# A GRU with attention: the last turn of the loop over the second half's scores is written out behind the loop

## The chip, the cores and the metric

The kernel runs on one core of a Trainium2 chip. The metric is the device time of one launch in microseconds (us), median of three runs. Engines are named as the profile names them: PE (TensorE, with PEld for its weight loads), DVE (VectorE), ACT (ScalarE), POOL (GpSimd) and SP (SyncE, which here only issues DMAs).

## The reference

For a batch of 1024 sequences of 200 steps with 128 features each:

```
aw  = targets @ W_w.T + W_b
att = softmax(sum(aw * history, -1), axis=time)      # one weight per sequence and step
for t in range(200):                                 # h starts at zero
    u = sigmoid(xu_t + h @ hu_w.T + hu_b) * att_t
    r = sigmoid(xr_t + h @ hr_w.T + hr_b)
    g = tanh(xg_t + r * (h @ hg_w.T + hg_b))
    h = (1 - u) * h + u * g
out = concat([h, targets[:, 0]]) @ ln2_w.T + ln2_b
```

where xu, xr and xg are products of the history at step t with 128x128 weights. The scores of a sequence must be complete before its recurrence can start, because of the softmax.

## The kernel before

The batch is cut into two groups of 512 sequences, group 1 again into two halves of 256. The work has three parts.

*Scores.* They are worked out in "bodies" of 20 units. For a unit PE multiplies four blocks of data by `w_att` (`unit_a`, L561: four matmuls of 128x129 in plain fp32), and DVE forms four dot products of the results with the targets (L1026). Half 1 of group 1 takes 5 bodies, half 2 takes 5, and group 2 takes 10. The data come through four buffers (`pair_buf`, 2.6 MB each, five units), which SP reloads when DVE has used them (`free`, a wait for `a_dots`).

*Recurrence beside the scores.* While half 2 is scored, half 1 already does its first steps, one step in every ten units, on half the columns (`half_body(0, i)`); while group 2 is scored, half 2 does the same (`half_body(1, i)`). The first body of each of the two scoring stages is written out (`first_body(s)`), as it also holds the softmax of the half that has just been scored; the others are turns of a loop, whose waits compare semaphores with register values worked out by an instruction of their own.

*The state loop.* When group 2 is scored, a stretch of straight code opens both groups' recurrences (L732 and the lines after it on PE, L1159 and after on DVE). Then a loop takes the two groups by turns (`slot`, 92 turns of four slots on PE). After it, group 1 is done, and group 2 does its last 14 steps alone on halves of its columns, in straight code.

So each engine's program is a chain of loops and straight stretches. On PE and DVE they are: loop over half 1's scores (on DVE its first body is written out); `first_body(0)`; **loop over half 2's scores**; `first_body(1)`; loop over group 2's scores; opening of the states; state loop; straight end. No scheduler is at work: the order is that in which the code is written, and engines wait for each other by semaphores alone. ACT, POOL and SP have programs and loops of their own, which the diff does not touch.

Of the kernel before, what the change touches and what calls it, by code (L numbers as in the profile page):

```python
# [8 lines left out]
ENGINE = mybir.EngineType  # L9
# [8 lines left out]
def bass_attention_gru(nc, pair_a, pair_b, targ0, w_att_in, w_all, out):  # L18
# [8 lines left out]
    BODIES = (T // (2 * BODY), T // (2 * BODY), T // BODY)  # L27
# [34 lines left out]
    with ExitStack() as ctx:  # L62
# [162 lines left out]
        def x_side(s, n):  # L225
            return SIDE[(n + 1) % 2 if s == 0 else (n + 1 if n == ALONE else n) % 2]
# [317 lines left out]
        def _(pe):  # L544
# [85 lines left out]
            def update_of_history(n, q, s, cols, low, of=None):  # L630
                pe.wait_ge(xl_done, low)
                pe.wait_ge(u_done, n - 1)
                from_history(u_ps[q], XU, s, cols, True, False, of)

            def reset_of_history(n, s, cols, of=None):
                pe.wait_ge(r_done, n)
                from_history(r_ps, XR, s, cols, True, False, of)
# [65 lines left out]
            def half_body(s, i):  # L703
                late = bass.ds(pe.snap(((i * -1 + (2 ** 4 - 1 + BODIES[0])) // 2 ** 4) * (N // 2)), N // 2) if s == 1 else SIDE[0]
                for j in range(BODY):
                    z, at = j // HALF, j % HALF
                    n = i * 2 + (z - 1 if s == 0 else z - 1 + OPENED)
                    m = i * 2 + (z - 1 if s == 0 else z - 1 + ALONE)
                    cols, of = late if z == 0 else SIDE[s], x_side(s, z + 1)
                    if at == 1:  # L710
                        update_of_history(n + 1, 0, x_pre, cols, m + 1, of)
                    if at == 2:
                        pe.wait_ge(row_out, m)
                        reset_of_history(n, x_pre, cols, of)
                    if at == 3:
                        reset_of_state(0, cols, m)
                    if at == 4:
                        pre_update_of_state(cols)
                    if at == 5:
                        att_row(n, m, cols)  # L720
                        pre_candidate_of_state(n, cols)
                    if at == 8:
                        candidate_of_history(n, 0, x_pre, cols, of)
                    unit_a(s + 1, i, j)
# [2 lines left out]
            pe.wait_ge(w_lo_ready, 1)  # L727
            for s in range(2):
                first_body(s)
                with nc.Fori(1, BODIES[s + 1], engines=(ENGINE.PE,), hint_back_edge=True) as i:  # L730
                    half_body(s, i)
            update_of_history(MAIN + 1, 0, MAIN % XB, FULL, PRE)  # L732
            pe.wait_ge(row_out, PRE)
            reset_of_history(MAIN, MAIN % XB, FULL)
# [274 lines left out]
        def _(dve):  # L1009
# [21 lines left out]
            def max_of_dots(s, i, half):  # L1031
                g, ks = blocks(s)
                dve.wait_ge(a_dots, ready(s, i, half))
                nc.vector.reduce_max(part_max[:, ks, bass.ds(i * 2 + (half + g * 2 * BODIES[0]), 1)]
                                     .rearrange("p k a -> p (k a)"), dots_of(s, half % 2), AX.X).then_inc(sm_part, 1)

            def dots(s, i, j, opening=False):
                if j == 0 and not opening:
                    dve.wait_ge(a_sum, i * 2 + (2 * (FIRST[s] // BODY) - 1))
                    dve.wait_ge(sm_part, i * 2 + (2 * (FIRST[s] // BODY) - 1))  # L1040
                if j == 1 and not opening:
                    if s > 0 and isinstance(i, int):
                        max_of_dots(s - 1, BODIES[s - 1], -1)
                    else:
                        max_of_dots(s, i, -1)
                if j == HALF and not opening:
                    dve.wait_ge(a_sum, i * 2 + 2 * (FIRST[s] // BODY))
                    dve.wait_ge(sm_part, i * 2 + 2 * (FIRST[s] // BODY))
                if j == HALF + 1:
                    max_of_dots(s, i, 0)  # L1050
                unit_a(s, i, j)
# [66 lines left out]
            for j in range(BODY):  # L1118
                dots(0, 0, j, opening=True)
# [25 lines left out]
            def half_body(s, i):  # L1145
                late = bass.ds(dve.snap(((i * -1 + (2 ** 4 - 1 + BODIES[0])) // 2 ** 4) * (N // 2)), N // 2) if s == 1 else SIDE[0]
                for j in range(BODY):
                    if j % HALF == RESET_AT:
                        z = j // HALF
                        n = i * 2 + (z - 1 if s == 0 else z - 1 + OPENED)  # L1150
                        pre_reset(n, i * 2 + (z - 1 if s == 0 else z - 1 + ALONE - 1), late if z == 0 else SIDE[s])
                    dots(s + 1, i, j)

            dve.wait_ge(ident_ready, 1)
            for s in range(2):
                first_body(s)
                with nc.Fori(1, BODIES[s + 1], engines=(ENGINE.DVE,), hint_back_edge=True) as i:
                    half_body(s, i)
            max_of_dots(2, BODIES[2], -1)  # L1159
            softmax_max(2)  # L1160
            softmax_inverse(2)
# [71 lines left out]
```

## Time and profile before

| | us |
|---|---|
| median of 3 runs | 2151.76 (2151.26 to 2152.43) |
| the profiled execution, its own time | 2153.14 |
| span in the trace of that execution | 2151.3 |

The span runs from the first to the last instruction; 1.8 us of the profiled execution's own time lie around it. PE is busy for 2090.6 us of the span, DVE for 1770.8, ACT for 1289.0 and POOL for 1111.7. The scores and what runs beside them fill the span up to about 507 us, the opening of the states the next 13 us, the state loop the time up to about 2067 us, and the straight end the rest.

### The profile page before, as it was taken

The page shows a single profiled execution, that of the slowest core. Times are in us where ns is not written, and L with a number is a line of the kernel's source. Part 1 is how long each engine was busy: PE and PEld are TensorE (multiplying, and loading weights), DVE is VectorE, ACT ScalarE, POOL GpSimd, SP SyncE. Part 2 cuts the span into 40 slices and gives each one's busy share as a digit, 9 for nine tenths or more (in the row PEclk, how much of TensorE's full clock was granted, in tenths as well). Part 3 has the DMA queues.
Part 4 walks back from the last instruction along what each step waited for, and adds up shares of the span by engine and source line. Part 5 has one row for each costly group of instructions (what it writes and reads, how often), then busy time and mean ns, then how long its engine had stood idle before and what let it go on. Part 6 is the DMA issues. An engine that isn't in the chain of part 4 may idle for free.

```text
span 2151.3 us, 39047 instructions
## 1 busy us (share of the span) xinstructions
PE 2090.6 (97%) x10984; PEld 1749.6 (81%) x10984; DVE 1770.8 (82%) x5284; ACT 1289.0 (60%) x2270; POOL 1111.7 (52%) x977
## 2 busy tenths in 40 slices
PE   6889999999999999999999999999999999999998
PEld 6779899998777777777777777777777777777787
DVE  7989999998777777777877778777787777877787
ACT  1012222225777777777777777777777777777776
POOL 0013323334556665566655666556665566655654
PEclk9999999999999999999999999999999999999999
DMA  9999999998343234234323423432342334234220
GB/s 402 430 428 429 427 407 429 429 428 309 132 157 112 100 132 157 97 122 142 126 97 126 167 97 117 135 138 97 122 168 100 109 133 148 97 122 155 74 94 16
DMA packets 101184, 414.68 MB, mean 193 GB/s; under 512 B 5264, under 2 KB 53008, under 8 KB 79904
## 3 DMA queue, kind: packets, MB, share of 16 engines
q1 hardware_dynamic: 101152, 414.31, 50.2%
q8 instruction: 13, 0.21, 0.0%
q14 instruction: 19, 0.16, 0.0%
HBM read 412.95 MB, written 1.34 MB: 193 GB/s over the span
## 4 chain that ended last, share of the span: by engine, by line
PE 82%; DMA 10%; DVE 5%; issue 2%; ACT 1%; POOL 0%; DVEq 0%; SPq 0%; POOLq 0%; ACTq 0%
DMA pair_buf<-in_pair_a 5%; DMA pair_buf<-in_pair_b 5%; PE xg_ps L599 5%; PE xg_ps L601 4%; PE xg_ps L600 4%; PE r_ps L609 4%; PE r_ps L605 4%; PE r_ps L599 4%; PE r_ps L600 4%; PE u_ps L600 4%; PE u_ps L599 4%; PE u_ps L601 4%; PE r_ps L606 4%; PE u_ps L605 4%; PE u_ps L609 4%; PE r_ps L601 4%
## 5 line engine op out<-in xcount | busy, mean ns | idle before, releaser
L432 POOL TENSOR_TENSOR x_lo<-pair_buf,x_hi 128x512 fp32r<-128x512 f32 (+1 forms) x394 | 496.6, 1260 | 613.3 <-ACT x_hi L861 613.3
L475 POOL TENSOR_TENSOR ua<-u,att_all 128x512 f32<-128x512 f32 (+1 forms) x399 | 500.3, 1254 | 42.1 <-ACT u L852 41.5
L843 ACT ACTIVATE xg_ps<-xg_ps,w_nat 128x512 f32<-128x512 f32 (+1 forms) x399 | 258.1, 647 | 363.9 <-PE xg_ps L601 363.8
L1075 DVE SCALAR_TENSOR_TENSOR keep<-ua,h_ps 128x512 f32<-128x512 f32 (+1 forms) x398 | 266.2, 669 | 230.1 <-POOL ua L475 227.7
L852 ACT ACTIVATE u<-u_ps,gate_bias 128x512 f32<-128x512 f32 (+1 forms) x428 | 282.5, 660 | 92.4 <-PE u_ps L609 92.4
L1096 DVE TENSOR_TENSOR h_lo<-h_ps,h_hi 128x512 fp32r<-128x512 f32 (+1 forms) x397 | 267.6, 674 | 83.7 <-ACT h_hi L857 77.8
L847 ACT ACTIVATE r<-r_ps,gate_bias 128x512 f32<-128x512 f32 (+1 forms) x428 | 282.2, 659 | 88.1 <-PE r_ps L609 70.1
L1091 DVE SCALAR_TENSOR_TENSOR xg_ps<-hg_ps,w_nat,r 128x512 f32<-128x512 f32 (+1 forms) x399 | 291.3, 730 | 1.5 <-PE xg_ps L627 0.8
L1085 DVE TENSOR_TENSOR h_ps<-xg_ps,keep 128x512 f32<-128x512 f32 (+1 forms) x396 | 269.8, 681 | 13.5
L1080 DVE TENSOR_TENSOR xg_ps<-ua,xg_ps 128x512 f32<-128x512 f32 (+1 forms) x399 | 267.7, 671 | 6.1 <-ACT xg_ps L843 5.7
L1026 DVE CUSTOM_DVE_ANT_0 prod_junk<-h_ps,pair_buf 128x128 f32<-128x128 f32 x800 | 236.6, 353 | 21.1 <-PE h_ps L561 20.1
L561 PE MATMUL h_ps<-w_att,pair_buf 128*128 128x129 f32 x1600 | 221.8, 282 | 31.4 <-DMA pair_buf<-in_pair_a 22.8
L861 ACT ACTIVATE x_hi<-pair_buf 128x512 fp32r<-128x512 f32 (+1 forms) x394 | 239.7, 608 | 2.3 <-issue 2.3
L561 PEld LDWEIGHTS h_ps<-w_att,pair_buf 128*128 128x128 f32 x1600 | 199.2, 193 | 38.9 <-DVE s_dots L1026 21.0
L857 ACT ACTIVATE h_hi<-h_ps 128x512 fp32r<-128x512 f32 (+1 forms) x397 | 228.1, 575 | 0.5 <-DVE h_ps L1169 0.4
L599 PE MATMUL xg_ps<-x_hi,w_lo 128*128 128x512 f32 (+1 forms) x428 | 170.2, 398 | 5.4 <-DVE xg_ps L1091 4.1
L600 PE MATMUL u_ps<-x_hi,w_hi 128*128 128x512 f32 (+1 forms) x428 | 162.9, 380 | 3.6 <-issue 3.6
L605 PE MATMUL r_ps<-h_hi,w_hi 128*128 128x512 f32 (+2 forms) x425 | 164.5, 387 | 1.9 <-ACT h_hi L857 1.8
L599 PE MATMUL r_ps<-x_hi,w_lo 128*128 128x512 f32 (+1 forms) x428 | 165.5, 387 | 0.0
L599 PE MATMUL u_ps<-x_hi,w_lo 128*128 128x512 f32 (+1 forms) x428 | 165.3, 386 | 0.0
L605 PE MATMUL u_ps<-h_hi,w_hi 128*128 128x512 f32 (+2 forms) x425 | 163.9, 386 | 0.0
L600 PE MATMUL r_ps<-x_hi,w_hi 128*128 128x512 f32 (+1 forms) x428 | 162.9, 381 | 0.0
(112 smaller groups left out, 4389.0 us busy)
## 6 DMA issues: line engine op xcount, KB each, us to landing
pair_buf<-in_pair_a SPq DMA_DIRECT2D x40, 2560.0 KB, 17.6
att_all<-att_dram SPq DMA_DIRECT2D x76, 1280.0 KB, 8.4
pair_buf<-in_pair_b SPq DMA_DIRECT2D x30, 2560.0 KB, 16.9
pair_buf<-in_pair_b SPq DMA_DIRECT2D x40, 1280.0 KB, 9.5
pair_buf<-in_pair_a SPq DMA_DIRECT2D x38, 640.0 KB, 5.2
pair_buf<-in_pair_a SPq DMA_DIRECT2D x36, 512.0 KB, 4.5
pair_buf<-in_pair_b SPq DMA_DIRECT2D x10, 1536.0 KB, 14.5
pair_buf<-in_pair_b SPq DMA_DIRECT2D x10, 1024.0 KB, 16.5
```

The costliest lines, as they stand in the source:

```text
L432: nc.gpsimd.tensor_tensor(x_lo[s][:, cols], x[:, cols], x_hi[s][:, cols].bitcast(F32), ALU.subtract)\
L475: nc.gpsimd.tensor_tensor(ua_sb[q][:, cols], u_sb[q][:, cols], att_bc[g][:, c, since(g, t) % TC, cols], ALU.mult)\
L561: last = nc.tensor.matmul(v[:, k * VC:k * VC + P + 1], x, w_att[:, :], start=True, stop=True, skip_group_check=True)
L599: nc.tensor.matmul(dst[:, cols], lo(w), x_hi[s][:, of], start=start, stop=False, skip_group_check=True)
L600: nc.tensor.matmul(dst[:, cols], hi(w), x_hi[s][:, of], start=False, stop=False, skip_group_check=True)
L605: nc.tensor.matmul(dst[:, cols], hi(w), h_hi[g][:, cols], start=start, stop=False, skip_group_check=True)
L847: nc.scalar.activation(r_sb[q][:, cols], r_ps[:, cols], ACT.Sigmoid, bias=gate_bias[:, 1:2])\
L852: nc.scalar.activation(u_sb[q][:, cols], u_ps[bank_of][:, cols], ACT.Sigmoid, bias=gate_bias[:, 0:1])\
L1080: nc.vector.tensor_tensor(xg_ps[q][:, cols], ua_sb[q][:, cols], xg_ps[q][:, cols], ALU.mult)\
L1085: nc.vector.tensor_tensor(dst[:, cols], xg_ps[q][:, cols], keep_sb[q][:, cols], ALU.subtract)\
L1091: nc.vector.scalar_tensor_tensor(out=xg_ps[q][:, cols], in0=hg_ps[:, cols], scalar=bias(B_HG), in1=r_sb[q][:, cols], op0=ALU.add, op1=ALU. ...
L1096: nc.vector.tensor_tensor(h_lo[g][:, cols], h_ps[g][:, cols], h_hi[g][:, cols].bitcast(F32), ALU.subtract).then_inc(hl_done, 1)
```

## The change

The loop over half 2's scores is shortened by one turn on PE and DVE (turns 1 to 3 in place of 1 to 4), and the body of that turn stands written out behind it, ahead of `first_body(1)`. The work and its order are the same. In the written-out body the waits have constants, so it has no register instructions, and the step of `max_of_dots` is told apart by its turn's number.

```
-                with nc.Fori(1, BODIES[s + 1], engines=(ENGINE.PE,), hint_back_edge=True) as i:
+                with nc.Fori(1, BODIES[s + 1] - (1 - s), engines=(ENGINE.PE,), hint_back_edge=True) as i:
                     half_body(s, i)
+                if s == 0:
+                    half_body(s, BODIES[1] - 1)
...
-                    if s > 0 and isinstance(i, int):
+                    if s > 0 and isinstance(i, int) and i == 0:
                         max_of_dots(s - 1, BODIES[s - 1], -1)
...
-                with nc.Fori(1, BODIES[s + 1], engines=(ENGINE.DVE,), hint_back_edge=True) as i:
+                with nc.Fori(1, BODIES[s + 1] - (1 - s), engines=(ENGINE.DVE,), hint_back_edge=True) as i:
                     half_body(s, i)
+                if s == 0:
+                    half_body(s, BODIES[1] - 1)
```

PE, behind the branch that closes the loop over half 2's scores. `u_ps0<-x_hi4,w_lo` is the first matmul of a gate. Before, `first_body(1)` stands there:

```order
L730 COMPARE_AND_BRANCH
L561 MATMUL h_ps0<-w_att,pair_buf0 128x129 x2
L561 MATMUL h_ps1<-w_att,pair_buf0 128x129 x2
L561 MATMUL u_ps1<-w_att,pair_buf0 128x129 x2
L561 MATMUL xg_ps1<-w_att,pair_buf0 128x129 x2
L599 MATMUL u_ps0<-x_hi4,w_lo 128x256
L600 MATMUL u_ps0<-x_hi4,w_hi 128x256
L601 MATMUL u_ps0<-x_lo4,w_hi 128x256
```

Now the written-out body stands there:

```order
L730 COMPARE_AND_BRANCH
L561 MATMUL h_ps0<-w_att,pair_buf0 128x129 x2
L561 MATMUL h_ps1<-w_att,pair_buf0 128x129 x2
L599 MATMUL u_ps0<-x_hi4,w_lo 128x256
L600 MATMUL u_ps0<-x_hi4,w_hi 128x256
L601 MATMUL u_ps0<-x_lo4,w_hi 128x256
L561 MATMUL u_ps1<-w_att,pair_buf0 128x129 x2
L561 MATMUL xg_ps1<-w_att,pair_buf0 128x129 x2
```

What follows the loop's exit is now a plain body (80 matmuls of scores, 40 of the recurrence and 10 separate waits); `first_body(1)` and all that comes after it stands that much further back in PE's program.

DVE, from the branch that closes the same loop. `neg_max<-part_max` is the softmax's maximum, the part of `first_body(1)` that a plain body has not. Before:

```order
L1157 COMPARE_AND_BRANCH
...
L1026 ISA prod_junk,s_dots0<-xg_ps1,pair_buf0 128x128
L1026 ISA s_dots0 128x1
L1057 TENSOR_REDUCE neg_max<-part_max 128x2
L1026 ISA prod_junk,s_dots0<-h_ps0,pair_buf0 128x128
```

Now, at the same place:

```order
L1159 COMPARE_AND_BRANCH
...
L1028 ISA prod_junk,s_dots0<-xg_ps1,pair_buf0 128x128
L1028 ISA s_dots0 128x1
L1028 ISA prod_junk,s_dots0<-h_ps0,pair_buf0 128x128
```

The softmax has moved one body away from the loop's exit, and DVE's later code stands 168 instructions further back.

## Rows read from the trace of the kernel before

**Rows 1.** Stretches: start:end, length; busy us of PE, PEld, DVE, ACT, POOL; clock; DMA share; GB/s.

```profile
160.00:210.00 50.00, 47.75 (x406) 46.72 (x406) 47.90 (x335) 11.61 (x32) 16.65 (x24) 1.00 1.01 430
...
260.00:285.00 25.00, 19.65 (x142) 18.32 (x142) 18.09 (x126) 7.83 (x19) 4.18 (x5) 0.93 0.96 391
285.00:310.00 25.00, 25.00 (x210) 24.44 (x209) 24.82 (x174) 6.77 (x19) 9.97 (x14) 1.00 1.01 415
310.00:360.00 50.00, 49.96 (x429) 49.20 (x427) 49.51 (x350) 11.99 (x33) 17.75 (x26) 1.00 1.00 429
```

**Rows 2.** The same view, the state loop as one stretch.

```profile
520.00:2066.00 1546.00, 1545.86 (x6621) 1228.96 (x6620) 1229.14 (x1840) 1119.73 (x1839) 935.93 (x736) 1.00 0.36 127
```

**Rows 3.** The chain that ended last, 255 to 300 us: start, us, what.

```profile
261.79 3.59 issue
...
274.37 2.53 issue
```

**Rows 4.** Timeline of PE, 256 to 273 us: start, us, line, tiles, idle before.

```profile
258.60 0.71 PE L561 MATMUL xg_ps<-w_att,pair_buf 128*128 128x129 f32 x4
...
265.38 0.39 PE L600 MATMUL u_ps<-x_hi,w_hi 128*128 128x256 f32 x1 [3.59 <-issue]
```

**Rows 5.** Timeline of DVE, 262 to 278 us.

```profile
266.37 0.35 DVE L1026 CUSTOM_DVE_ANT_0 prod_junk<-h_ps,pair_buf 128x128 f32<-128x128 f32 x1 [3.21 <-PE h_ps L561]
...
269.97 0.35 DVE L1026 CUSTOM_DVE_ANT_0 prod_junk<-h_ps,pair_buf 128x128 f32<-128x128 f32 x1 [0.86 <-PE h_ps L561]
...
276.90 0.08 DVE L1026 DVE_READ_ACCUMULATOR2_ANT s_dots<- 128x1 f32 x1 [2.53 <-issue]
```

**Rows 6.** DMA queues from 263.0 to 264.1 us: kind, packets, MB, share.

```profile
q8 instruction: 1, 0.02, 6.0%
```

**Rows 7.** The page: instruction queues over the span, and a group of matmuls.

```profile
q8 instruction: 13, 0.21, 0.0%
q14 instruction: 19, 0.16, 0.0%
...
L561 PE MATMUL h_ps<-w_att,pair_buf 128*128 128x129 f32 x1600 | 221.8, 282 | 31.4 <-DMA pair_buf<-in_pair_a 22.8
```

**Rows 8.** Timeline of PE, 140 to 152 us.

```profile
140.72 0.94 PE L561 MATMUL h_ps<-w_att,pair_buf 128*128 128x129 f32 x6 [1.02 <-issue]
```

**Rows 9.** Timeline of DVE, 145 to 149 us.

```profile
148.36 0.08 DVE L1026 DVE_READ_ACCUMULATOR2_ANT s_dots<- 128x1 f32 x1 [2.21 <-issue]
```

**Rows 10.** Timeline of all engines, 2066 to 2077 us: DVE and PE.

```profile
2074.00 0.69 DVE L1085 TENSOR_TENSOR h_fin<-xg_ps,keep 128x512 f32<-128x512 f32 x1 [0.79 <-DVE xg_ps L1080]
...
2075.15 0.39 PE L599 MATMUL xg_ps<-x_hi,w_lo 128*128 128x256 f32 x1 [1.63 <-DVE xg_ps L1091]
```

**Rows 11.** DMA queues from 2072.2 to 2072.7 us.

```profile
q14 instruction: 1, 0.01, 3.8%
```

**Rows 12.** Timeline of PE, 506 to 521 us.

```profile
506.24 0.71 PE L561 MATMUL xg_ps<-w_att,pair_buf 128*128 128x129 f32 x4
...
512.52 0.61 PE L570 MATMUL h_ps<-ident,scores 128*128 128x128 f32 x4
...
516.34 0.50 PE L609 MATMUL r_ps<-h_lo,w_hi 128*128 128x512 f32 x1 [0.65 <-DVE h_lo L1096]
```

**Rows 13.** DMA queues from 512.3 to 513.4 us.

```profile
q1 hardware_dynamic: 201, 0.41, 99.2%
q8 instruction: 1, 0.02, 5.9%
```

**Rows 14.** Timeline of DVE, 512 to 520 us.

```profile
516.20 0.69 DVE L1080 TENSOR_TENSOR xg_ps<-ua,xg_ps 128x512 f32<-128x512 f32 x1
```

**Rows 15.** A stretch at half the granted clock, in the view of rows 1.

```profile
266.70:270.10 3.40, 3.40 (x18) 3.40 (x17) 2.27 (x17) 0.84 (x2) 0.00 (x0) 0.50 1.00 419
```

**Rows 16.** Timeline of PE, 43 to 46 us.

```profile
43.39 0.71 PE L561 MATMUL u_ps<-w_att,pair_buf 128*128 128x129 f32 x4 [2.10 <-DMA pair_buf<-in_pair_a]
```

**Rows 17.** Timeline of PE, 140 to 152 us, a later row.

```profile
148.84 0.71 PE L561 MATMUL xg_ps<-w_att,pair_buf 128*128 128x129 f32 x4 [2.08 <-DVE s_dots L1026]
```

## The prediction

> **What bounds the kernel now.** I read the view of stretches first. In the state loop PE is busy for 1545.86 us of 1546 [rows 2]: what delays PE ahead of that loop or behind it is paid in full, and the change touches nothing inside it but its place in the programs. In the scoring part the DMA queue is what sets the pace: 430 GB/s from 160 to 210 us, and again 429 from 310 to 360 [rows 1]. In between, where half 2's scores end and group 2's begin, it moved only 391 and 415 GB/s. Against 430 that is 39 x 25 + 15 x 25 = 1350 KB not moved, or 3.1 us of the DMA's time, and since the scores end when the last data are in, these 3.1 us are on the path.
>
> The chain of waits says why: two pieces of it are "issue", 3.59 us from 261.79 and 2.53 us from 274.37, time in which an engine waited for nothing that the profile shows [rows 3]. The timelines place them. PE stands still for 3.59 us between two matmuls of one gate [rows 4], and DVE runs dry for 3.21 us and, while PE then works at half clock, 0.86 us more; later DVE itself stands for 2.53 us between an operation and the read of its own accumulator, which wait for nobody [rows 5]. DVE loses 3.21 + 0.86 + 2.53 = 6.6 us. The view of the DMA queues gives the cause: in the middle of PE's pause one packet of the queue for instructions passes [rows 6]. It is code being fetched.
>
> **Where code is fetched.** Over the span queue 8 carries 13 packets and 0.21 MB, so 16 KB each, queue 14 19 packets and 0.16 MB, so mostly 8 KB [rows 7]. I counted instructions in the programs' order. A plain fp32 matmul is issued twice (PE works at h_ps for scores 40 times a body, 800 times in 20 bodies, and the trace has 1600 [rows 7]), each a weight load and a matmul; the others once. PE's first pause of this kind is at 140.72, 1.02 us [rows 8]. From there to the one at 265.38 lie 280 instructions of `first_body(0)`, 452 of the loop's body and 36 behind it: 768, three times 256, and 16 KB over 256 is 64 bytes an instruction. DVE's pauses, at 148.36 (2.21 us) [rows 9] and 276.90, lie 104 + 217 + 63 = 384 apart, three times 128, as 8 KB packets would have it. So PE's code comes in blocks of 256 and DVE's in blocks of 128, and an engine pauses at the first border of a block behind a loop's exit. At other borders in straight code neither pauses. A third DVE pause fits the same count: from 276.90 on there are 110 instructions to the loop over group 2's scores, 219 in it, 22 in the opening, 23 in the state loop, 374 in all; the border at 384 is the tenth behind the state loop, `h_fin<-xg_ps,keep` (L1085). There DVE stands for 0.79 us [rows 10], with a packet of queue 14 ahead of it [rows 11].
>
> **Term 1, the exit of the loop over half 2's scores.** This exit comes one body sooner, and the distances from it to the borders are as before: 36 instructions on PE, 63 on DVE. They fall now in the written-out body, in its second unit on PE and its seventh or eighth on DVE. Both pauses stay, with the half clock behind the first. DVE again loses some 6.6 us, one body earlier, on a DMA queue that is as full. What is gained is that `first_body(1)` with its softmax no longer adds to the same delay, and that the written-out body has no register instructions. The nearest row for what a body can win is the stretch from 310 us, where DVE works 49.51 us in 50 against 47.90 when the DMA sets the pace [rows 1]: 1.6 in 50, so 0.8 us in a body of 24.4 (four buffers of 2.6 MB at 430 GB/s). Bounds are 0 and 0.8 in a body; I take 0.5 us off.
>
> **Term 2, the exit of the loop over group 2's scores.** PE's code behind the new body is 80 x 4 + 40 x 2 + 10 = 410 instructions further back, DVE's 168. On PE, before, 347 instructions of `first_body(1)` behind the border and 463 of the loop make 810; the next border, 1024, is 214 behind the exit, inside the state loop, and the block was there in time. Now it is 810 + 410 = 1220, and the next border, 1280, is 60 behind the exit. Counted out, this is the third transpose of L570, at about 512.75 in the old times [rows 12]. When can the block be there? The old kernel fetches its next block at this exit too: the packet passes in 512.3 to 513.4, beside a queue at 99.2% [rows 13], some 6 us after the loop's last unit at 506.24 [rows 12]. In the pause at 265.38 the packet is through at 264.1 and PE goes on 1.3 us later [rows 4, 6]. So the block is usable at 513.4 + 1.3 = 514.7, and PE stands for 514.7 - 512.75 = 1.95 us. It waits here for DVE's h_lo for 0.65 us anyway [rows 12], and that work does not hang on the transposes' end. Net 1.3 us, in full, since PE works without a gap from there on. From below this is bounded by the 6.8 us between the loop's last unit and the end of the pause in [rows 4]: 506.24 + 6.8 = 513.0, a pause of 0.3, covered by the 0.65. From above it is 1.95.
>
> DVE: 329 + 168 = 497 behind the pause border, the next border at 512, 15 behind the exit. That is the product L1080 at 516.20 [rows 14]. A pause of up to 2.5 us stands there, but its fetch is asked for while DVE waits, and the product needs the tanh of PE's candidate, which is itself 1.95 us late. Between 0 and 2.53 - 1.95 = 0.6 us; I take 0.
>
> **Term 3, the exit of the state loop.** DVE's border has gone from there: the next is 98 instructions behind the exit, and PE's is 34. Both blocks that hold the loop are now entered before it starts, in straight code, where in the old kernel the block behind was always fetched in time; I take them as there. DVE's 0.79 us at L1085 fall away. PE's wait of 1.63 us for the reset product behind it shrinks by as much [rows 10]: 0.8 us gained. If the block is not there, DVE pauses again later, for the 0.79 of the same row up to 2.5: bounds -0.8 and +1.7.
>
> **Sum.** -0.5 + 1.3 - 0.8 = 0.0. The profiled execution, 2153.14 us with a span of 2151.3, stays as it is, and so does the median of the runs, 2151.76, which is 1.38 lower than the profiled one. I say 2151.8.
>
> **A rule weighed.** The Trainium skill, page "Runtime: NRT & Kernel Launch", section "Instruction fetch mechanics", says that a sequencer fetches the next page while it executes the current one, in blocks of 16 KiB or 256 instructions, and that a branch out of the window forces a fetch. For PE the block agrees with 768 between pauses; for DVE 384 does not, and the packets of 8 KB decide against it. By its first half alone neither exit would pause, as the code behind an exit is the next in order.
>
> **Rivals.**
> *The new pause drags the clock down: slower.* PE's granted clock is halved from 266.7 to 270.1, right behind the pause of 3.59 [rows 15], and also behind one of 2.10 at 43.39 [rows 16]; but not behind 2.08 at 148.84 [rows 17]. A new pause of 1.95 is just at that edge. 3.4 us at 1.2 GHz in place of 2.4 cost PE 1.7 us, in a place where it has no slack: 2151.8 + 1.7 = 2153.5. It decides from a pause of about 2 us up. Chance 15%.
> *The block for the opening comes in time: slightly faster.* If the fetch takes the 6.8 us of [rows 4], term 2 is nothing: 2151.8 - 1.3 = 2150.5. Against it stands the packet at 512.3 in the old kernel. 15%.
> *Straight code is fetched ahead, also behind an exit: faster.* Then the pauses of 3.59 and 2.53 vanish with the written-out body, the 3.1 us of lost DMA time come back, and term 2 is nothing: 2151.8 - 2.6 - 1.3 = 2147.9. The first half of the skill's rule gives this; against it, the old exit's code stands straight behind it too, and paused. 5%.
> *The state loop turns dearer.* Its blocks differ: PE's loop lay over a border and now lies in one block. If each of 91 turns lost or won 0.05 us, that is 4.6 us. PE's 1545.86 of 1546 leaves nothing to win, and DVE's loop lay in one block already without harm. 3%: 2156.4.
>
> **How the numbers follow.** The forecast's own case has 55%, from 2150.9 (term 1 at 0.8, term 3 as taken, pause 1.4) to 2152.8 (term 1 at 0, DVE's 0.6 added). The remaining 7% are pauses of other lengths, fetches lasting from 5 to 8 us. The range runs from 2149.6 to 2154.4: it takes in the first two rivals, and leaves out the last two and half of the rest. About 0.2%, 4.3 us, is what a measurement can tell from no change. Below 2147.5 nearly nothing ends, 3%; above 2156.1, the last rival and the worst of term 3 together with the clock, 5%; within, 92%.
>
> **What would show it.** In the changed kernel's trace: PE "issue" of 3 to 4 us near 241 us and DVE "issue" of 2 to 3 us near 252, both one body sooner than now, and none in `first_body(1)`; a PE "issue" of 1 to 2 us at L570 near 512; DVE at L1080 right behind; DVE without a pause at `h_fin` and PE's wait there near 0.85. The DMA's shortfall moves to the stretch from 235 to 285. The prediction is wrong if the first pauses are gone, if PE's clock is halved near 515, or if a pause stands in the straight end.

## The result and the profile after

The changed kernel took 2157.11 us (median of 12 runs, 2155.39 to 2159.49), the kernel before 2151.79 us on the same chip (12 runs, 2150.9 to 2153.2). The ratio is 1.0023, with a 95% interval of 1.0015 to 1.003: slower, by about 5 us, where the prediction said no change. Measured twice more it gave 1.0021 (1.0012 to 1.003) and 1.0022 (1.0012 to 1.0032).

The page of the changed kernel: busy times, the GB/s of 40 equal slices of 53.9 us, and the two queues that carry code.

```profile
PE 2095.7 (97%) x10984; PEld 1755.4 (81%) x10984; DVE 1770.9 (82%) x5284; ACT 1290.3 (60%) x2270; POOL 1113.7 (52%) x977
...
GB/s 400 431 416 431 401 416 427 430 428 307 142 135 145 97 122 164 103 106 134 149 97 122 162 106 102 134 153 97 122 151 116 98 134 157 97 122 147 81 93 15
...
q8 instruction: 15, 0.25, 0.0%
q14 instruction: 20, 0.16, 0.0%
```

Two more 16 KB blocks than in [rows 7] and one more 8 KB packet in queue 14, which carries the code of the engines other than PE: that is the written-out code. The counts of the instructions that keep an engine busy are those of before; only their places in memory and in time differ. The pauses are in the chain that ended last (start, us, what).

```profile
237.72 4.42 issue
243.57 1.69 PE h_ps L561 x8
252.08 3.56 issue
255.78 1.23 PE u_ps L561 x4
...
515.16 3.11 issue
518.27 1.01 PE h_ps L584 x3
```

The three are where the prediction put them, and in this profile all are longer: 4.42 against 3.59 and 3.56 against 2.53 in [rows 3], 3.11 against a forecast of 1.95. In two more profiles of the changed kernel they were 3.22, 3.42 and 2.98 us, and 4.01, 3.36 and 3.11. Around half 2's exit, first PE's timeline, then DVE's, then PE's once more where it waits for DVE:

```profile
242.13 0.80 PE L561 MATMUL xg_ps<-w_att,pair_buf 128*128 128x129 f32 x2 [4.42 <-issue]
```

```profile
242.97 0.35 DVE L1028 CUSTOM_DVE_ANT_0 prod_junk<-xg_ps,pair_buf 128x128 f32<-128x128 f32 x1 [4.59 <-PE xg_ps L561]
244.47 0.36 DVE L1028 CUSTOM_DVE_ANT_0 prod_junk<-h_ps,pair_buf 128x128 f32<-128x128 f32 x1 [0.86 <-PE h_ps L561]
...
255.64 0.08 DVE L1028 DVE_READ_ACCUMULATOR2_ANT s_dots<- 128x1 f32 x1 [3.56 <-issue]
```

```profile
255.78 1.23 PE L561 MATMUL u_ps<-w_att,pair_buf 128*128 128x129 f32 x4 [3.48 <-DVE s_dots L1028]
256.80 1.07 PE L561 MATMUL xg_ps<-w_att,pair_buf 128*128 128x129 f32 x4
```

The same region by stretches (columns as in [rows 1]; the last two are the ones behind the two pauses):

```profile
235.00:260.00 25.00, 16.75 (x118) 16.19 (x117) 14.95 (x101) 3.73 (x11) 6.12 (x9) 0.86 0.95 393
260.00:285.00 25.00, 24.50 (x200) 23.67 (x199) 24.46 (x173) 10.53 (x24) 7.64 (x9) 1.00 0.95 389
285.00:310.00 25.00, 24.41 (x204) 23.66 (x202) 24.55 (x168) 5.84 (x16) 8.72 (x12) 1.00 1.00 421
310.00:360.00 50.00, 49.99 (x429) 49.24 (x428) 49.48 (x351) 12.77 (x35) 17.76 (x25) 1.00 1.01 428
241.70:245.10 3.40, 2.97 (x14) 2.97 (x15) 1.27 (x8) 0.00 (x0) 0.00 (x0) 0.50 1.00 428
255.30:258.80 3.50, 3.02 (x14) 3.02 (x15) 2.92 (x21) 0.20 (x1) 0.26 (x1) 0.51 0.55 234
```

Before there was one stretch at half clock behind the exit [rows 15]; now there are two, behind PE's own pause and behind its wait for DVE.

The opening, PE's timeline and then its stretches:

```profile
514.44 0.72 PE L584 MATMUL h_ps<-ident,att_first 128*128 128x128 f32 x5
518.27 1.01 PE L584 MATMUL h_ps<-ident,att_first 128*128 128x128 f32 x3 [3.11 <-issue]
519.07 1.06 PE L570 MATMUL h_ps<-ident,scores 128*128 128x128 f32 x4
519.78 0.78 PE L599 MATMUL r_ps<-x_hi,w_lo 128*128 128x512 f32 x1
```

```profile
514.50:518.00 3.50, 0.66 (x6) 0.47 (x4) 1.41 (x4) 1.75 (x3) 1.26 (x1) 1.00 1.04 375
518.20:521.60 3.40, 3.33 (x11) 2.98 (x12) 1.70 (x3) 1.09 (x2) 0.00 (x0) 0.50 0.07 23
```

The four transposes that took 0.61 us in [rows 12] take 1.06: the clock is halved for 3.4 us. Behind the state loop, DVE and then PE:

```profile
2079.45 0.69 DVE L1082 TENSOR_TENSOR xg_ps<-ua,xg_ps 128x512 f32<-128x512 f32 x1
2080.18 0.69 DVE L1087 TENSOR_TENSOR h_fin<-xg_ps,keep 128x512 f32<-128x512 f32 x1
```

```profile
2081.32 0.39 PE L599 MATMUL xg_ps<-x_hi,w_lo 128*128 128x256 f32 x1 [0.87 <-DVE xg_ps L1093]
```

DVE's pause of [rows 10] is gone and PE's wait of 1.63 us is 0.87.

Every comparison below uses the same five numbers, four of them read from PE's loop branches, in one profile each. "Scores" is the end of the last turn of the loop over group 2's scores; "last load" is when the last of the 16 parts of the last full buffer of the scores landed (each load into `pair_buf` adds 16 to its semaphore, one for each part); "opening" is from the end of the scores to the start of the state loop; "loop" is the state loop; "end" what lies behind it. The ratio is to the kernel before on the same chip.

```
kernel                       last load  scores  opening    loop    end   median   ratio
before                         498.7   506.39   12.93   1547.41  84.60  2151.8
changed                        501.5   509.18   16.70   1547.71  84.08  2157.1  1.0023
  again (f1_after_again)       500.1   507.69   16.62   1546.53  82.68  2156.4  1.0021
  again (j2_after_third)       501.4   509.05   16.73   1547.11  83.86  2157.0  1.0022
e1_pe_alone                    499.6   507.16   12.99   1547.70  83.44  2153.0  1.0003
  again (j1_pe_alone_again)    499.3   506.89   13.25   1548.67  83.73  2153.6  1.0008
e2_dve_alone                   500.7   508.30   13.47   1547.31  83.96  2153.3  1.0006
before, PE +90 (e5)            499.0   506.60   12.99   1548.00  84.52  2152.7  1.0004
  again (i3)                   499.0   506.64   12.98   1546.19  84.46  2152.9  1.0005
PE alone, PE +90 (i2)          499.1   506.70   12.98   1546.44  83.43  2152.6  1.0005
DVE alone, PE +90 (i1)         500.3   507.90   13.83   1546.72  84.25  2154.1  1.0008
changed, PE +90 (e3)           500.1   507.74   13.54   1546.63  83.92  2153.6  1.0007
  again (i4)                   500.4   508.10   13.49   1546.80  83.90  2153.7  1.0008
before, PE +150 (f3)           499.6   507.22   12.98   1548.39  84.57  2155.0  1.0013
PE all written (f4)            500.4   508.05   12.98   1546.73  84.53  2154.1  1.0009
changed, DVE +50 late (f2)     504.4   512.05   15.18   1548.13  86.29  2162.9  1.0048
changed, DVE +50 (h1)          501.4   509.06   15.06   1548.71  86.45  2159.5  1.0035
PE alone, DVE +128 (h2)        502.2   509.81   12.98   1547.92  84.43  2157.5  1.0022
before, PE +84, DVE +16 (h3)   498.7   506.41   12.98   1553.15  83.05  2157.9  1.0028
changed, PE +90, DVE +50 (h4)  501.1   508.75   12.92   1546.88  87.76  2157.5  1.0025
```

So the changed kernel loses 1.3 to 2.8 us in the scores and 3.7 to 3.8 in the opening. Less the 0.8 us by which PE's wait behind the state loop is shorter, that is 4.2 to 5.8 us, and the medians differ by 4.3 to 5.3. The end and the state loop differ by a microsecond or two from profile to profile whatever the kernel (the loop from 1546.2 to 1548.7, but for h3), which hides the 0.8 us at `h_fin` in this table; the wait itself shows it. The interval of a ratio is about 0.0009 to either side, and 0.0014 in f2 and h1.

### The profile page after: what moved, and what is told of

The parts are those of the page before. It is cut to its first block, busy times and chain, and to the rows that moved or that the text cites. A ratio compares the mean times of both kernels' runs of the same rounds, so it can differ in the third digit from the quotient of the medians.

```text
span 2157.7 us, 38956 instructions
## 1 busy us (share of the span) xinstructions
PE 2095.7 (97%) x10984; PEld 1755.4 (81%) x10984; DVE 1770.9 (82%) x5284; ACT 1290.3 (60%) x2270; POOL 1113.7 (52%) x977
## 4 chain that ended last, share of the span: by engine, by line
PE 86%; DMA 6%; DVE 5%; issue 2%; ACT 1%; DVEq 0%; POOL 0%; SPq 0%; POOLq 0%
PE h_ps L561 5%; PE xg_ps L599 5%; DMA pair_buf<-in_pair_a 5%; PE xg_ps L601 4%; PE r_ps L609 4%; PE xg_ps L600 4%; PE r_ps L605 4%; PE r_ps L599 4%; PE u_ps L600 4%; PE u_ps L609 4%; PE u_ps L606 4%; PE r_ps L601 4%; PE r_ps L600 4%; PE hg_ps L606 4%; PE u_ps L599 4%; PE u_ps L601 4%
## 5 line engine op out<-in xcount | busy, mean ns | idle before, releaser
L601 PE MATMUL r_ps<-x_lo,w_hi 128*128 128x512 f32 (+1 forms) x428 | 163.0, 381 | 0.0
```

Source lines behind the costliest of these rows:

```text
L601: return nc.tensor.matmul(dst[:, cols], hi(w), x_lo[s][:, of], start=False, stop=stop, skip_group_check=True)
```

## The experiments

**One engine at a time.** The written-out body is kept on one engine, and the other's loop is as before.

```
-  with nc.Fori(1, BODIES[s + 1], engines=(ENGINE.PE,), hint_back_edge=True) as i:
+  with nc.Fori(1, BODIES[s + 1] - (1 - s), engines=(ENGINE.PE,), hint_back_edge=True) as i:
       half_body(s, i)
+  if s == 0:
+      half_body(s, BODIES[1] - 1)
```

> PE's program is that of the changed kernel, with the last body of half 2's scores written out; DVE's loop is as before. Theory (PE's code borders behind the two loop exits decide): PE pauses near 242 us (4.4 us) and in the opening near 518 us (3.1 us, with half clock behind it), as in the changed kernel, and DVE pauses again for 0.8 us at h_fin in the straight end. Time 2157.1 + 0.8 = 2157.9 us, from 2156.5 to 2158.5. Rival (the extra time is DVE's, whose code now has a border 15 instructions behind the exit of the loop over group 2's scores): about 2152, since DVE's code is as before.

> DVE's program is that of the changed kernel, PE's loop is as before. Theory (PE's borders decide): PE's pauses stay at 262 us (3.6 us) and there is none in the opening; DVE's pause of 0.8 us at h_fin is gone. Time 2151.8 - 0.8 = 2151.0 us, from 2150.4 to 2152.4. Rival (the extra time is DVE's): about 2157.

Measured: 2152.95 (ratio 1.0003, 0.9994 to 1.0012) and 2153.33 (1.0006, 0.9997 to 1.0015). Both theories are wrong: PE's code alone was to give 2157.9 us, and without it 2151.0. DVE's alone, the rival, was to give 2157. Neither engine alone carries the 5 us. PE alone has the pause at half 2's exit at full length, 4.33 us at 241.88, and yet its scores end only 0.8 us later. It has the pause in the opening too, at the same matmul, but short:

```profile
514.07 0.60 PE L584 MATMUL h_ps<-ident,att_first 128*128 128x128 f32 x3 [0.90 <-issue]
```

**Borders moved.** Instructions at the start of PE's program, where it waits for its first data, shift every later border of its code against the work. Two of these waits make one instruction; 180 make 90.

```
             pe.wait_ge(watt_in, DMA)
+            for _ in range(180):
+                pe.wait_ge(watt_in, DMA)
```

> The changed kernel with 90 instructions more at the start of PE's program, all waits on a semaphore that has been reached, while PE waits for its first data anyway. They move every border of PE's code 90 instructions forward in the work. Distances from a loop's exit to the next border, in instructions: half 1's scores 82 to 248, half 2's 36 to 202, group 2's 49 to 215, state loop 23 to 189. Theory (a block is asked for at the exit and takes 6 to 7 us to come, so only a border reached sooner costs anything): no pause of PE near 139, 242 and 518 us, no half clock behind them, opening 3.8 us shorter than in the changed kernel and half 2's exit at least 2.5 us shorter. Time 2157.1 - 6.3 = 2150.8 us or down to 2148.5 if the DMA time that the kernel before lost there comes back too. Rival (the body written out costs by itself, by its place or its instructions): 2157.

> The kernel before with the same 90 instructions at the start of PE's program. Distances: half 1's exit 82 to 248, half 2's 36 to 202, group 2's 203 to 113, state loop 177 to 87. Theory (borders reached too soon behind an exit): PE's pause of 3.6 us near 262 us and that of 1.0 us near 140 are gone with the half clock, DVE's own pauses of 2.2 and 2.5 us stay. Most of the 3.1 us that the DMA lost there comes back: 2151.8 - 2.2 = 2149.6 us, from 2148.5 to 2151. Rival (the pauses are not tied to the borders of PE's code, or DVE's own pause by itself costs the DMA as much): 2151.8.

Measured: 2153.63 (1.0007, 0.9998 to 1.0016) and 2152.73 (1.0004, 0.9995 to 1.0013). PE's "issue" pauses are gone from the scores and the opening in both, as the count of borders says. The changed kernel's opening is 3.2 us shorter by it; its scores end 1.4 us sooner than in its first profile, but no sooner than in its second. The time gains 3.5 us of the 6.3 that were expected. The kernel before, of which a gain of 2.2 us was expected, gains nothing at all from the loss of its 3.59 us pause, as the rival had it: its scores end at 506.60 instead of 506.39. This is the run that contradicts the prediction's first paragraph, and its second profile (i3) has it in stretches:

```profile
260.00:285.00 25.00, 22.34 (x166) 21.04 (x166) 20.92 (x148) 8.67 (x21) 6.45 (x8) 0.93 1.00 423
285.00:310.00 25.00, 25.00 (x211) 24.43 (x210) 24.82 (x172) 6.42 (x17) 8.27 (x12) 1.00 1.01 428
310.00:360.00 50.00, 48.19 (x410) 47.12 (x409) 48.45 (x337) 11.53 (x32) 18.44 (x26) 1.00 1.01 429
```

The 391 and 415 GB/s of [rows 1] are 423 and 428 here, so the "3.1 us of the DMA's time" did come back, and the scores end at the same time. From 310 us PE and DVE now idle, which they do not in [rows 1]. The landings say why. A load is spread over 16 parts, and the unit that uses it waits for the last. In the kernel before, the last part of each load lands 4.4 us behind the first from 174 us on, and it alone is 2.5 us behind the second last. In the steady state its pace is 6.1 us a load, 30.5 for five. Around the pause it takes 33.6 us for five loads with PE's pause (265.7 to 299.3) and 33.5 without (266.1 to 299.6). So the slow part does fall 3 us behind here, in three steps of 1.0 us each, but just as much without PE's pause. In the dip of the GB/s the fast parts are idle for a while; the slow one has work queued all along: in i3, behind half 2's exit, every load is issued 7.9 us or more before the last part of the load ahead of it lands. Six loads in a row, the time at which the last part lands and how far the first part is ahead of it, in us:

```
before               last part lands  265.7  271.8  276.5  286.0  292.1  299.3
                     first part ahead   4.4    4.4    5.4    6.4    4.1    4.6
before, PE +90 (i3)  last part lands  266.1  273.1  277.8  286.4  292.5  299.6
                     first part ahead   4.1    5.1    6.0    6.0    6.0    7.0
```

**More of the same, and a repeat.**

> The changed kernel once more, on the same chip as the next three, with a second profile. The parts run before gave 2153.0 for PE alone and 2153.3 for DVE alone, so the 2157.1 of both together is more than their sum of excesses. Theory (code and pauses cost time in three ways: each 16 KB block of PE's code takes about 1 us of the one DMA engine that lags, pauses of PE and DVE that come close together let that engine run dry, and the opening has a pause with half clock behind it): 2157.1 again, with scores ending 2.8 us late and an opening 3.8 us longer. Rival (the first measurement fell on an unlucky chip or run): 2153 to 2154.

> The changed kernel with 50 instructions more at the start of DVE's program, waits on a semaphore that has been reached, while DVE waits for its first data. DVE's border behind half 2's exit moves from 63 to 13 instructions, so that DVE's pause falls where it waits for PE's own pause at 242 us anyway, instead of 12 us later; the border in the opening, 15 instructions behind the exit, moves away. Theory (the two pauses one after the other used up the 11 us that the slowest DMA engine's queue holds): the smallest lead of a load over the end of the load ahead of it rises from 2.8 to 5 us or more, scores end 1 to 1.5 us sooner; PE's opening keeps its pause. 2157.1 - 1.3 = 2155.8 us, from 2154.5 to 2156.5. Rival (pauses on DVE cost nothing, only PE's do): 2157.1.

> The kernel before with 150 instructions more at the start of PE's program: the border behind the exit of the loop over group 2's scores moves from 203 to 53 instructions, where the changed kernel has it (49), and the one behind half 2's exit from 36 to 142. Nothing is written out, DVE's code is untouched. PE starts its first unit some 5 us late, which the stream of loads may hide in part. Theory: a pause of PE of 1 to 3 us in the opening, with half clock behind it where it is long, and no pause near 262 us. Opening 13.0 + 0.1 (as with PE alone) to 16.7 us (as in the changed kernel). 2152 to 2156. Rival (the opening's pause comes with the written-out body, not with the border): 12.9 us, no pause.

> All four turns of PE's loop over half 2's scores are written out, DVE's loop is as before; 60 instructions more at the start of PE's program keep the borders behind the other exits away from the opening (235 instructions) and the straight end. PE has no loop exit there, so no pause near 262 us, but 1188 more instructions are fetched, 4.6 blocks of 16 KB. Theory (each block passes in about 1 us on the DMA engine that is last to deliver every load, and sets the pace): 4 to 5 us more DMA time, the last load of the scores lands at 498.7 + 4.4 = 503.1 us instead of 498.7, and the time is 2152.1 + 4.4 = 2156.5 us, from 2155 to 2158. Rival (only pauses cost, code in straight order is free): 2149 to 2152.

The repeat gave 2156.39: the first measurement was no chance. f2, expected to gain 1.3 us by its 50 instructions, lost more than 5 (2162.86). Its waits did not stand at the start of DVE's program, but behind its loop over half 1's scores:

```
             dve.wait_ge(ident_ready, 1)
+            for _ in range(100):
+                dve.wait_ge(ident_ready, 1)
```

There 50 instructions took 4.9 us of DVE, and together with the pauses at that exit the loads ran dry: one was issued 2.0 us after the last part of the load ahead of it had landed, and the scores end 2.9 us later than in the first profile of the changed kernel. So delays do cost, once they exceed the lead of the loads (from the issue of a load to the landing of the last part of the one ahead of it), some 11 us in the steady state; the shortest lead behind half 2's exit was 4.9 us before and 2.8, 2.8 and 3.0 in three profiles of the changed kernel. From half 2's exit on f2 needed 263.8 us for the last 43 loads where the changed kernel needed 266.1 and 265.0, as expected of two pauses that fall together. f3 (2154.99; 1.0013, 1.0004 to 1.0022) has the border in the opening without any written-out code, and a pause there:

```profile
513.82 0.60 PE L586 MATMUL h_ps<-ident,att_first 128*128 128x128 f32 x3 [0.58 <-issue]
```

So the pause comes from the border, but 0.6 us is not 3.1. Its scores end 0.8 us later, since PE's first units are delayed; the other 2 us of its 2.9 I can't place. f4 (2154.11 where 2156.5 was expected; 1.0009, 1.0 to 1.0018) sinks the theory that each block of PE's code costs 1 us. Six blocks passed between 190 and 270 us, and against the kernel before the last part was 2.4 us late at 182.7 us and 3.3 at 275.1: 0.9 us for six blocks. The 2.4 us come from half 1's exit, where PE paused for 5.3 us and a load was issued 0.6 us after the one ahead of it had landed. At the end 1.7 us are left.

**DVE's borders, and three arrangements.** The waits now stand behind the two memsets at the start of DVE's program.

```
                 nc.vector.memset(prod_junk[:, j, :, :], 0.0).then_inc(a_dots, 2)
+            for _ in range(100):
+                dve.wait_ge(a_dots, 2)
```

> The changed kernel with 50 instructions more at the very start of DVE's program, before its first scores (the run before had them behind the loop over half 1's scores, where they cost 5 us of DVE's time). DVE's border behind half 2's exit moves from 63 to 13 instructions, next to PE's pause; the border in the opening moves from 15 to 93. Theory (PE's and DVE's pauses one after the other use up the lead of the loads): the shortest lead behind half 2's exit is 5 us or more instead of 2.8, and the loads of the scores take 1.2 to 2.2 us less from half 2's exit on (263.8 us for 44 loads in the run before, against 266.0 and 265.0). PE's opening keeps its pause. 2156.8 - 1.6 = 2155.2 us, from 2153.5 to 2156.5. Rival (only PE's pauses count): 2156.8.

> PE's last body of half 2's scores written out, DVE's loop as before, but with 128 waits on a reached semaphore at the start of DVE's program: its borders fall at the same instructions, its code is 8 KB longer, nearly as long as in the changed kernel. PE alone had a pause of 0.9 us in the opening, with PE's block there 4.5 us behind the exit; the changed kernel, with the same PE program, 3.1 us, with the block 6.6 us behind it. Theory A (where the code lies in memory, or how much of it there is, decides which DMA engine brings a block and behind what it queues): pause of about 3 us, opening 16 us or more, 2152.9 + 3.5 = 2156.5 us. Theory B (DVE's work in the opening, or the time at which it runs, decides): pause 0.9 us, 13.0 us, 2153 us.

> The kernel before with 84 instructions more at the start of PE's program and 16 at the start of DVE's. PE has no border close behind an exit, DVE's border at h_fin behind the state loop moves from 10 to 122 instructions. It is the arrangement with the fewest pauses. If pauses behind exits were the loss, it would gain 3.1 us in the scores and 0.8 us behind the state loop: 2148. By what the last runs showed (without PE's pause the scores end at the same time, since the slowest of the 16 DMA engines never ran dry there) only the 0.8 us remain: 2151.5, from 2150.8 to 2152.8.

> The changed kernel with 90 instructions more at the start of PE's program and 50 at the start of DVE's: no PE pause at half 2's exit or in the opening, DVE's border at half 2's exit at 13 and in the opening at 93. PE's 90 alone gave 2153.6 with a DVE pause of 1.4 us in the opening (13.5 us long). Theory (what remains is DVE's opening pause and the blocks of the written-out code): opening 13.0, 2153.6 - 0.6 = 2153.0 us, from 2152 to 2154. Rival (writing out costs by itself on DVE): 2153.6 or more.

All four missed: 2159.49, 2157.46, 2157.93 and 2157.46, slower than before by 0.22 to 0.35%. The stages show where. Moving a border away from one place puts it in another. In h3 it is the first turn of the state loop, where DVE pauses and PE waits behind it, and the state loop begins its second turn 6 us late:

```profile
524.72 0.69 DVE L1079 SCALAR_TENSOR_TENSOR keep<-ua,h_ps 128x512 f32<-128x512 f32 x1 [4.47 <-issue]
```

In h1, h4 and f2 it is the straight end, where DVE is idle for 2.7 to 2.8 us ahead of `keep` and PE behind it for 2.0 to 2.1 (end 86.3 to 87.8 us instead of 84). h2 lost 3.1 us at the start, since 128 waits take 12.5 us. All four hold an answer all the same. h4's opening is as short as expected (12.92 us), and h1's loads did what was expected of them: the shortest lead is 5.5 us, and the last 43 loads take 264.2. h2 has the changed kernel's PE program and a DVE program nearly as long: its pause in the opening is 0.90 us, so the size of DVE's code does not make it 3. And h1 and f2 have pauses of 2.97 and 3.10 us in the opening without half clock behind them. The stretches of h1:

```profile
518.00:520.00 2.00, 1.94 (x12) 1.76 (x13) 1.16 (x2) 0.87 (x2) 0.00 (x0) 1.00 0.12 36
520.00:522.00 2.00, 2.00 (x13) 1.61 (x12) 1.61 (x3) 1.69 (x4) 0.00 (x0) 1.00 0.02 5
```

Their openings take 15.06 and 15.18 us against 16.62 to 16.73: the half clock costs 1.5 us (PE needs 3.8 us from the end of the pause to its L577 in the changed kernel and 2.3 in h1), and the pause of 3 us net of PE's old wait of 0.65 [rows 12] the other 2.2.

**Who ends the scores later.** With PE's borders out of the way in all, one engine, the other, both or none is written out.

> DVE's last body of half 2's scores written out, PE's loop as before, PE's borders moved by 90 instructions so that PE has no pause at any exit of the scores. Theory A (DVE's written-out code and its pause in it end the scores later): last load at 500 or later, as in the changed kernel so moved (500.1), against 499.0 for the kernel before so moved. Time about 2153.5. Theory B (the blocks of PE's written-out code do): last load at 499.0, time 2152.7 - 0.7 (h_fin) + 0.5 (DVE's pause in the opening) = 2152.5.

> PE's last body of half 2's scores written out, DVE's loop as before, PE's borders moved by 90. Theory A (DVE's part ends the scores later): last load at 499.0, time 2152.7. Theory B (blocks of PE's code): last load at 500.1 (two more 16 KB blocks than in the kernel before so moved, each about 1 us of one DMA engine), time 2153.8.

> The kernel before with 90 instructions more at the start of PE's program, once more: last load at 499.0 within 0.3, 2152.7. If it differs by more than 0.5 from its first profile, the differences of about 1 us between these four are chance.

> The changed kernel with 90 instructions more at the start of PE's program, once more: last load at 500.1 within 0.3, opening 13.5, 2153.6. If it differs by more than 0.5 from its first profile, the differences of about 1 us between these four are chance.

This is clean. The last load lands at 499.0, 499.0 and 499.1 where DVE's loop is as before, at 500.1, 500.3 and 500.4 where its last body is written out. The repeats agree within 0.3 us. PE's written-out code, 410 instructions in two more blocks, costs nothing; DVE's 168 cost 1.0 to 1.2 us, by the times of the last 43 loads of the scores, which leave out what happened ahead of half 2's exit:

```
43 loads, us     PE's borders as they are    moved by 90 instructions
before           263.5                       263.5 (e5), 263.4 (i3)
PE alone         264.2 (e1), 264.1 (j1)      263.4 (i2)
DVE alone        265.7 (e2)                  264.5 (i1)
changed          266.1, 265.0, 266.3         264.4 (e3), 264.6 (i4)
  DVE's by 50    264.2 (h1)                  263.4 (h4)
```

Read across, the table gives what PE's pause costs, the place of its borders included: 0.1 us in the kernel before, 0.7 to 0.8 in PE alone, 1.2 in DVE alone, 0.4 to 1.9 in the changed kernel. Its last row, with DVE's borders moved by 50 instructions as well, limits what was said of DVE's code: h4 too has DVE's last body written out, and loses nothing by it. There, while two packets of queue 14 pass at 242.9 and 248.5 us, the second last part of a load falls 0.9 us behind its pace and the last one 0.1. So the 1.0 to 1.2 us hold for DVE's borders where the changed kernel has them.

The times of the kernels with PE's borders moved by 90 follow: 2152.6 to 2152.9 with DVE's loop as before and 2153.6 to 2154.1 with its last body written out. The difference is about the size of an interval. In DVE alone (i1) the last part's step is seen directly: the load due at 254.1 lands at 256.0, and its distance from the second last part grows from 2.0 to 3.9. From 248.0 to 254.5 us two packets of queue 14 pass, and DVE stands behind its border:

```profile
250.18 0.08 DVE L1028 DVE_READ_ACCUMULATOR2_ANT s_dots<- 128x1 f32 x1 [3.84 <-issue]
```

```profile
q1 hardware_dynamic: 148, 2.72, 99.2%
q14 instruction: 2, 0.02, 0.6%
```

In i2 two of PE's blocks pass at 240.7 and 253.1 and no load is late. In i3 four packets of queue 14 pass from 266 to 294 us, and the last part is late by three steps of 1.0 us; in i1, e3 and i4 five packets pass from 248 to 291 us, and it is late by four such steps. That a fetch of DVE's code costs the slowest part about 1 us is read from these coincidences; the trace names neither the DMA engine of a packet nor the engine that it is for, so the mechanism is argued, and the 1.0 to 1.2 us are measured.

**The size of the pause in the opening.**

> PE alone written out, once more. If the time of the fetch in the opening is chance from run to run, the pause is 0.9 us or about 3 us, and the times of the runs spread as widely as those of the changed kernel (4 us). If DVE's program decides it, the pause is 0.9 us again and the time 2153.

> The changed kernel, a third profile. If the time of the fetch is chance from run to run, the pause is 0.9 or 3 us. If DVE's program decides it, it is 3.0 us a third time and the time 2156.5 to 2157.

PE alone: 1.17 us again, 2153.62 (1.0008, 0.9998 to 1.0017). The changed kernel: 3.11 us a third time, 2156.99. So with PE's border at this place DVE's written-out body goes with the longer pause. The block comes 6.6 us behind PE's exit in three profiles of the changed kernel, 6.4 and 6.7 in h1 and f2, and 4.5 to 4.8 us behind it where DVE's loop is as before (e1, j1, h2). How DVE's program does that stays open: its length does not (h2), nor the place of its border (h1). Nor is it all of DVE's doing: in the twenty profiles the packet comes either 4.1 to 4.8 or 5.9 to 6.7 us behind this exit, i2 has 6.4 with DVE's loop as before, and the same program gave 4.1 and 6.0 us in two profiles (i3 and e5), and 4.2 and 6.0 (e3 and i4). So part of it can change from run to run.

## Why the prediction was wrong

**Where the pauses stand: right.** PE at 242, DVE at 255, PE in the opening, none at `h_fin`: all four where the count of 256 and 128 instructions put them, and the runs with shifted borders removed PE's on demand. My count was 11 instructions off in the opening, in `att_first_row` (L584) instead of at L570.

Two terms of the sum failed, the first in its mechanism and the second in its size.

**Term 1, the exit of half 2's loop, -0.5 forecast, +1.3 to +2.8 measured.** Its mechanism was wrong in three places. First, "since the scores end when the last data are in, these 3.1 us are on the path" put a dip of the mean GB/s down to the pauses. The GB/s is a mean over 16 engines, and the scores end with the slowest part. That part falls 3.1 us behind its pace here, which is the same number by luck: it falls as far without PE's pause. Second, "DVE again loses some 6.6 us, one body earlier" took the pauses, and so their price, as the same. In the first profile they grew to 4.42 and 3.56 us, and with 4.59 + 0.86 + 0.19 + 0.16 us of DVE's waits behind PE and its own 3.56 DVE lost 9.4 us, which brought the shortest lead of the loads down to 2.8 us. PE's pause, which cost the loads 0.1 us in the kernel before, costs them 0.4 to 1.9 in the changed one. It varies from profile to profile: the profile with PE's shortest pause, 3.22 us, has the smallest loss. Third, I gave the written-out code no price of its own: DVE's costs 1.0 to 1.2 us. The 0.5 us off is shown by no run: PE's written-out body, without register instructions, gains nothing (i2 against i3).

**Term 2, the opening, +1.3 forecast, +3.7 to +3.8 measured.** The mechanism was right and its size off, by 2.4 to 2.5 us. The packet passed 6.6 us behind the exit instead of 5.9 and PE went on 1.37 us behind its end, as assumed (1.3); the border came sooner by the 11 instructions: a pause of 3.11 us instead of 1.95. Then the first rival, which the sum had left at nothing, came true as written: half clock from 518.2 to 521.6 us, 1.7 us forecast, 1.5 measured. The prediction had named this as a sign of being wrong. I gave it 15% on the ground that 2 us "is just at that edge"; with a pause of 3.1 us it happened in three profiles of three of this program, but not in h1 and f2. The rival alone, 2153.5, would still have been too low.

DVE's border at L1080 was taken as 0, between 0 and 0.6. Where PE has no pause of its own to hide it, DVE stands there for 1.37 to 1.67 us and the opening is 0.5 to 0.9 us longer (e2, e3, i1, i4). In the changed kernel DVE waits there 1.01 us for ACT, behind PE's late candidate, and shows no pause of its own.

**Term 3, the exit of the state loop, -0.8: right.** PE's wait is 0.87 to 0.91 us where DVE's border has moved (the three profiles of the changed kernel, e2, e3) and 1.38 to 1.63 us where it hasn't (before, e1, e5, f3). PE has no pause at its border, forecast 34 instructions behind the exit, 23 by the corrected count. The state loop itself is unchanged, 1547.71 us against 1547.41: the fourth rival is out.

**The rule weighed.** The Trainium skill ("Runtime: NRT & Kernel Launch", section "Instruction fetch mechanics") has the next page of code fetched while the current one runs. By that rule the rival's 2147.9 would have come. Behind the exits of the scores' loops the traces disagree: PE stops at the first border there wherever it lies within 82 instructions of the exit, DVE wherever it lies within 68. Elsewhere they agree: with the border 113 instructions or more behind an exit PE never paused, nor in straight code. All the loops here carry a hint for their back edge (`hint_back_edge=True`; the trace has a BRANCH_PREFETCH_HINT in every turn), and no run leaves it out. Whether the exit of a loop without the hint would stop PE too is not tested.

## What to carry to other kernels

A dip in the mean GB/s is time lost only as far as the slowest part of each load falls behind by it; look at when the last part lands and at how far ahead the loads are issued before a pause is given a price. Code that is written out behind a loop moves every later block border: list the first border behind each later exit on every engine, and price a stop of 3 us and a possible half clock wherever that border is reached within some 6 us of the exit by an engine that has no slack (PE's packet came 3.6 to 6.7 us behind the exits of the scores' loops here). Nothing tried here beat the kernel before; most of the arrangements that removed one pause met another, and the kernel before with PE's borders moved by 90, which met no new one, was no faster for it.

## What the runs showed of the hardware

- In a load of 16 parts, the last part lagged the first by 4.4 us for 300 us on end (4.1 to 6.4 around the pause; 7.1 behind it in e5), and took the same 33.5 to 33.6 us for five loads whether the others idled or not.
- A fetch of 8 KB of DVE's code mostly goes with about 1 us more for that part, though its packet takes 0.31 to 0.33 us; in h4 two of them cost it 0.1 us. 16 KB of PE's, a packet of 0.9 to 1.1 us, often costs it nothing.
- The same pause of PE, 3.0 to 3.1 us in the same place, was followed by 3.4 us at half clock in three profiles and by none in two others (h1, f2), which differ in where DVE's code has its borders.
- A redundant pair of waits costs 0.1 us: 90 of them on PE 9.7 us, 50 on DVE 4.9 us. As padding they are only free where the engine idles longer than that.
